# Self attention, every second step: scores taken again with the keys on the rows, exponential written in the turned form

**Profiler page.** The page is one execution under the profiler, slowest core; times in us unless marked ns, Lnnn a source line. Parts: engine busy times, 40 slices in busy tenths (PEclk is TensorE's granted clock), DMA queues, the critical chain, the costliest instruction groups (busy, mean ns, idle before and its releaser), DMA issues.

```text
span 513.6 us, 9169 instructions
## 1 busy us (share of the span) xinstructions
PE 479.3 (93%) x3308; PEld 324.2 (63%) x3308; DVE 262.4 (51%) x653; ACT 193.1 (38%) x481; POOL 151.3 (29%) x182
## 2 busy tenths in 40 slices
PE   8979899899999989999999998889899899999991
PEld 8548675355456657888888876667667574444441
DVE  3347663121223876556758885786733226224351
ACT  1323241111113445555556666889841123100000
POOL 2322106001106315613326333330010775001142
PEclk9889999999999999999999999999998999999997
DMA  5999996479976776994534443468370254011100
GB/s 138 238 252 267 354 370 227 144 295 382 394 256 201 247 216 206 255 274 161 164 113 140 155 130 113 145 193 282 102 239 1 77 159 113 12 56 38 28 16 20
DMA packets 56873, 92.13 MB, mean 179 GB/s; under 512 B 10077, under 2 KB 44389, under 8 KB 56828
## 3 DMA queue, kind: packets, MB, share of 16 engines
q1 hardware_dynamic: 50076, 78.87, 49.5%
q0 software_dynamic: 5776, 12.13, 7.6%
q10 hardware_dynamic: 976, 0.53, 0.5%
HBM read 73.42 MB, written 18.43 MB: 179 GB/s over the span
## 4 chain that ended last, share of the span: by engine, by line
PE 69%; DVE 10%; DMA 7%; issue 4%; ACT 3%; SPq 3%; POOL 2%; ACTq 0%; POOLq 0%; DVEq 0%
PE pb L1646 64%; DMA consts<-in_consts 2%; SPq L447 1%; DMA arena<-in_L_xattn_Wk 1%; DVE nmx L1451 1%; POOL xs_dram L709 1%; DMA qx_dram<-big_r 1%; DMA split<-qx_dram 1%; DVE prob L1458 1%; PE pb L1846 1%; DMA hN<-yt_dram 1%; DVE x L1338 1%; DVE hN L1186 1%; DVE nmx L1395 1%; PE pb L1955 1%
## 5 line engine op out<-in xcount | busy, mean ns | idle before, releaser
L1646 PE MATMUL pb<-split 128*100 128x362 f32 (+3 forms) x352 | 83.5, 319 | 2.6 <-DVE nmx L1395 1.6
L1646 PE MATMUL pb<-ring,big 128*116 (+1 forms) x232 | 76.8, 578 | 0.0
L1395 DVE TENSOR_REDUCE nmx<-pb 100x1 f32<-100x361 f32 x128 | 62.4, 527 | 23.8 <-PE pb L1646 22.4
L1646 PEld LDWEIGHTS pb<-split 128*100 128x100 f32 (+2 forms) x352 | 58.6, 176 | 11.1 <-DVE nmx L1395 4.3
L1646 PEld LDWEIGHTS pb<-ring,big 128*116 128x116 f32 (+1 forms) x232 | 31.2, 162 | 42.0 <-issue 40.9
L1052 ACT ACTIVATE big<-pb 121x400 f32<-121x400 f32 (+1 forms) x96 | 48.2, 505 | 18.1 <-PE pb L1646 15.4
L777 POOL TENSOR_TENSOR shift<-consts,nmx 100x400 fp32r<-100x400 f32 x32 | 28.3, 886 | 69.7 <-DVE nmx L1395 66.6
L1646 PE MATMUL pb<-hT,wgu 128*128 128x400 f32 (+1 forms) x112 | 33.9, 439 | 3.2 <-ACT tT L985 1.3
L1646 PE MATMUL pb<-shift 100*121 100x400 f32 (+1 forms) x96 | 34.4, 358 | 0.1
L689 POOL TENSOR_TENSOR rstd<-std,minus_half 100x2 f32<-100x2 f32 (+2 forms) x13 | 11.8, 906 | 69.9 <-DVE std L1487 36.9
L1646 PE MATMUL pb<-wdn,big 128*100 128x256 f32 x128 | 29.2, 380 | 1.3 <-DVE big L1524 1.3
(11 more groups left out here) (284 smaller groups left out, 851.4 us busy)
## 6 DMA issues: line engine op xcount, KB each, us to landing
ring<-in_L_ffn_gate_up_proj SPq DMA_DIRECT2D x12, 1024.0 KB, 9.9
split<-kx_dram SPq DMA_DIRECT2D x16, 724.0 KB, 5.2
ring<-in_L_ffn_down_proj SPq DMA_DIRECT2D x12, 512.0 KB, 8.1
kx_dram<-split POOLq DMA_DIRECT2D x16, 362.0 KB, 4.3
ctxbuf<-in_L_ffn_gate_up_proj SPq DMA_DIRECT2D x4, 1024.0 KB, 9.7
ring<-in_L_ffn_W_experts SPq DMA_DIRECT2D x4, 1024.0 KB, 10.1
ctxbuf<-in_ctxT SPq DMA_DIRECT2D x10, 361.0 KB
split<-qx_dram SPq DMA_DIRECT2D x32, 100.0 KB, 2.6
```

What stands on the lines that cost most here:

```text
L1395: nc.vector.tensor_reduce(nmx[:, t % 4, q:q + 1], PB[SB[n % 3]][0:T, 0:CTX], AX.X, ALU.max, negate=True) \
L1646: return nc.tensor.matmul(o, l, r, start=start, stop=stop)
```

**Starting point.**

| what | us |
| --- | --- |
| median of 3 runs | 515.99 (513.41 to 516.67) |
| span of the profiled execution | 513.6 |
| TensorE busy in the span | 479.3 |
| VectorE busy | 262.4 |
| ScalarE busy | 193.1 |
| GpSimd busy | 151.3 |

**Reference program.**

```python
q = (src @ Wq).reshape(Bb, Tt, H, DH).transpose(0, 2, 1, 3)
k = (src @ Wk_c @ Wk).reshape(Bb, Tt, H, DH).transpose(0, 2, 1, 3)
v = (src @ Wv_c @ Wv).reshape(Bb, Tt, H, DH).transpose(0, 2, 1, 3)
q = _apply_rope(q, sin, cos)
k = _apply_rope(k, sin, cos)
attn = jnp.einsum('bhqd,bhkd->bhqk', q, k) / np.sqrt(DH).astype(np.float32)
attn = jax.nn.softmax(attn, axis=-1)
sa = jnp.einsum('bhqk,bhkd->bhqd', attn, v)
```

**Modification.** In odd steps ScalarE's four exponentials and the four transposes are left out. GpSimd multiplies the identity by the negated maximum, giving a diagonal of 100 x 100 for each head. TensorE takes the scores again with the keys on the rows into the bank that held the transposes, and adds the maximum by a product of ones with the diagonals. ScalarE's copy out of that bank becomes an exponential. The score bank is free once the maximum is taken. The probabilities before turning, now of even steps alone, have two buffers in place of three. The loads that overwrite a slot of queries and keys, and the load of the experts' second weights, wait for the turned scores in place of the scores. GpSimd's work is put in a new order, with the diagonals between the parts of the rotation.

```diff
 ON_VECTOR = 4
 
 
-def direct(n):
+def twice(n):
     return n % 2 == 1
 
 
...
         wge = wflat[:, 3 * W:3 * W + KT * (2 + NX)].rearrange("p (k n) -> p k n", k=KT)
         avsb = sb("avsb", [128, 2, NG, T])
         kvcT = big[:, 912:912 + NT]
-        prob4 = prob[:].rearrange("t u n -> t (u n)")[:, 0:3 * 4 * T].rearrange("t (u n) -> t u n", u=3)
+        prob4 = prob[:].rearrange("t u n -> t (u n)")[:, 0:2 * 4 * T].rearrange("t (u n) -> t u n", u=2)
+        self_diag = sb("self_diag", [T, 2, 4 * T], f32r)
         pT4 = big[:, 2800:2800 + 4 * 4 * T].rearrange("p (u n) -> p u n", u=4)
         hidS = big[:, 0:FT * NT].rearrange("p (f t) -> p f t", f=FT)
         hidE = big[:, 0:FT * NS].rearrange("p (f t) -> p f t", f=FT)
...
             load_self(1)
             store_self(4)
             store_self(5)
-            sp.wait_ge(s("d_s"), 2 * NG)
+            sp.wait_ge(s("d_pt"), 2 * NG)
             load_self(2)
             store_self(6)
             store_self(7)
-            sp.wait_ge(s("d_s"), 4 * NG)
+            sp.wait_ge(s("d_pt"), 4 * NG)
             load_self(3)
             for i, n in enumerate(("L1_ffn_W_shared_in", "L1_ffn_W1_shared")):
                 sp.dma_start(wgu2[:, i], A[n].rearrange("(k p) n -> p k n", p=128)).then_inc(s("ld_we"), 16)
-            sp.wait_ge(s("d_s"), NB * NG)
+            sp.wait_ge(s("d_pt"), NB * NG)
             for f in range(FT):
                 sp.dma_start(w2[:, f], A["L1_ffn_W2_experts"][:, 128 * f:128 * f + 128, :].rearrange("e p d -> p e d")) \
                     .then_inc(s("ld_down0"), 16)
...
                     last = clear_keys(0, SQW // 2 * (t - 20), SQW // 2 * (t - 19))
                     if t == 23:
                         last.then_inc(s("filled"), 1)
+
+            def self_minus_max(n):
+                pool.wait_ge(s("d_max"), n + 1)
+                if n >= 4:
+                    pool.wait_ge(s("d_pt"), n - 3)
+                nc.gpsimd.tensor_tensor(self_diag[:, n // 2 % 2].rearrange("t (h q) -> t h q", h=4),
+                                        ident[0:T, 0:T].unsqueeze(1).to_broadcast([T, 4, T]),
+                                        nmx[:, n % 4, 0:4].unsqueeze(2).to_broadcast([T, 4, T]), ALU.mult) \
+                    .then_inc(s("d_diag"), 1)
+
+            self_minus_max(1)
             pool.wait_ge(s("c_st"), NJ * NQUAD)
             clear_keys(1, 0, 2 * SQW).then_inc(s("filled"), 1)
             times_cos(4)
+            self_minus_max(3)
             inverse_root("d", only=3)
+            self_minus_max(5)
             low_part(4)
             times_cos(5)
+            self_minus_max(7)
+            self_minus_max(9)
             low_part(5)
+            self_minus_max(11)
             times_cos(6)
+            self_minus_max(13)
             times_cos(7)
             low_part(6)
+            self_minus_max(15)
             low_part(7)
-            inverse_root("e")
+            for n in range(17, NB * NG, 2):
+                self_minus_max(n)
+                if n == 27:
+                    inverse_root("e", only=0)
+            inverse_root("e", only=1)
+            inverse_root("e", only=2)
 
             pool.wait_ge(s("n_hN"), NB * (turn("e") + 1))
             pool.wait_ge(s("b_xs"), NB + 1)
...
                 act.wait_ge(s("d_pt"), m + 1)
                 if m >= 4:
                     act.wait_ge(s("d_av"), m - 3)
-                nc.scalar.activation(pT4[0:T, m % 4, :], PB[2 + m % 2][0:T, 0:4 * T], ACT.Copy).then_inc(s("d_ptsb"), 1)
+                nc.scalar.activation(pT4[0:T, m % 4, :], PB[2 + m % 2][0:T, 0:4 * T],
+                                     ACT.Exp if twice(m) else ACT.Copy).then_inc(s("d_ptsb"), 1)
 
 
             def d_sums_copy(b):
...
                 if n >= 2:
                     d_probs_copy(n - 2)
                 high_parts(NQUAD + n)
-                act.wait_ge(s("d_max"), n + 1)
-                if direct(n):
-                    if n >= 3:
-                        act.wait_ge(s("d_pt"), n - 2)
-                    for q in range(4):
-                        last = nc.scalar.activation(prob4[:, n % 3, T * q:T * q + T], PB[SB[n % 3]][0:T, T * q:T * q + T], ACT.Exp,
-                                                    bias=nmx[:, n % 4, q:q + 1])
-                    last.then_inc(s("d_p"), 1)
-                else:
-                    nc.scalar.activation(prob4[:, n % 3, :], prob4[:, n % 3, :], ACT.Exp).then_inc(s("d_p"), 1)
+                if not twice(n):
+                    act.wait_ge(s("d_max"), n + 1)
+                    nc.scalar.activation(prob4[:, n // 2 % 2, :], prob4[:, n // 2 % 2, :], ACT.Exp).then_inc(s("d_p"), 1)
                 if g == 2 and b >= 1:
                     d_sums_copy(b - 1)
                 if g == 3 and b >= 3:
...
                 if n < 4:
                     dve.wait_ge(s("c_diag"), NQUAD - 3 + n)
                 sc4 = PB[SB[n % 3]][0:T, 0:4 * T].rearrange("p (h t) -> p h t", h=4)
-                if n >= 4 and direct(n - 4):
-                    dve.wait_ge(s("d_p"), n - 3)
+                if n >= 4 and twice(n - 4):
+                    dve.wait_ge(s("d_diag"), (n - 4) // 2 + 1)
                 top = nc.vector.tensor_reduce(nmx[:, n % 4, 0:4], sc4, AX.X, ALU.max, negate=True)
-                if direct(n):
+                if twice(n):
                     top.then_inc(s("d_max"), 1)
                 else:
                     link(top)
-                    if n >= 3:
-                        dve.wait_ge(s("d_pt"), n - 2)
-                    nc.vector.tensor_tensor(prob4[:, n % 3, :].rearrange("t (h k) -> t h k", h=4), sc4,
+                    if n >= 4:
+                        dve.wait_ge(s("d_pt"), n - 3)
+                    nc.vector.tensor_tensor(prob4[:, n // 2 % 2, :].rearrange("t (h k) -> t h k", h=4), sc4,
                                             bc(nmx[:, n % 4, 0:4], T), ALU.add).then_inc(s("d_max"), 1)
 
             for t in range(AHEAD):
...
                 if n < 3:
                     pe.wait_ge(s("c_max"), 4 * NQUAD)
                 else:
-                    pe.wait_ge(s("d_p" if direct(n - 3) else "d_max"), n - 2)
+                    pe.wait_ge(s("d_max"), n - 2)
                 at = T * (b % 2)
                 for u in range(2):
                     last = mm(PB[SB[n % 3]][0:T, 2 * T * u:2 * T * u + 2 * T], self_q[slot][:, 2 * g + u, at:at + T],
                               self_k[slot][:, :, 2 * g + u, at:at + T], True, True)
                 last.then_inc(s("d_s"), 1)
+
+            def self_shifted(n):
+                b, g = n // NG, n % NG
+                slot, at = b // 2 % 2, T * (b % 2)
+                for q in range(4):
+                    u, odd = q // 2, q % 2
+                    mm(PB[2 + n % 2][0:T, T * q:T * q + T], self_k[slot][:, odd, 2 * g + u, at:at + T],
+                       self_q[slot][:, 2 * g + u, at:at + T], q == 0, False)
+                pe.wait_ge(s("d_diag"), n // 2 + 1)
+                mm(PB[2 + n % 2][0:T, 0:4 * T], ones_r[:, 0:T], self_diag[:, n // 2 % 2, :], False, True).then_inc(s("d_pt"), 1)
 
             def shifted_scores(t, j):
                 b, g, n = t // NG, t % NG, KEYS_OF[j]
...
                     self_scores(n)
                 if 2 <= n <= 4 * NB + 1:
                     m = n - 2
-                    pe.wait_ge(s("d_p"), m + 1)
                     if m >= 2:
                         pe.wait_ge(s("d_ptsb"), m - 1)
-                    for q in range(4):
-                        last = nc.tensor.transpose(PB[2 + m % 2][0:T, T * q:T * q + T], prob4[:, m % 3, T * q:T * q + T],
-                                                   ident[0:T, 0:T])
-                    last.then_inc(s("d_pt"), 1)
+                    if twice(m):
+                        self_shifted(m)
+                    else:
+                        pe.wait_ge(s("d_p"), m // 2 + 1)
+                        for q in range(4):
+                            last = nc.tensor.transpose(PB[2 + m % 2][0:T, T * q:T * q + T],
+                                                       prob4[:, m // 2 % 2, T * q:T * q + T], ident[0:T, 0:T])
+                        last.then_inc(s("d_pt"), 1)
                 for m in (n - 4, n - 3) if n >= 4 and n % 2 == 0 else ():
                     bq, g2 = m // 4, m % 4
                     pe.wait_ge(s("d_ptsb"), m + 1)
```

More of the change, by code:

```diff
@@ L417, in build @@
                   "c_diag", "c_st", "c_p", "c_av", "c_avsb", "c_turn", "c_att", "c_attT", "c_y", "c_res"]
-        names += ["d_kvc", "d_kvcsb", "d_k", "d_ksb", "d_swap", "d_cos", "d_rot", "d_v", "d_vsb", "d_s", "d_max", "d_p",
+        names += ["d_kvc", "d_kvcsb", "d_k", "d_ksb", "d_swap", "d_cos", "d_rot", "d_v", "d_vsb", "d_s", "d_max", "d_p", "d_diag",
                   "d_pt", "d_ptsb", "d_av", "d_att", "d_y", "d_x2", "d_sq",
```

**Forecast.** The prediction took TensorE and ScalarE as both nearly full in the self attention's 32 steps: of 16.9 us off ScalarE perhaps 7 return before TensorE binds, less 3.2 added to TensorE, about 4 us gained. It predicted 512.0 us, range 505 to 519.

**Effect.** Change in run time: +0.92%.

The changed kernel takes 519.81 us (median of 4 runs, 518.12 to 520.65); the kernel before, run beside it, 515.69 us (513.41 to 516.67). The ratio is 1.0092, 95% interval 1.0059 to 1.0124: slower by nearly 1%. The span of the profiled execution is 516.3 us against 513.6.

The account below looks back on a forecast made before the run.

Parts of the forecast that it names:

- GpSimd gains 16 products of 0.91 us where it was mostly idle: Self attention's steps: GpSimd's products with the identity, 0.91 us each, stand in place of the exponentials' 1.05 us.
- Of 16.9 us taken off ScalarE perhaps 7 come back: Every second self attention step: sixty-four exponentials leave ScalarE, 16.9 us; perhaps 7 us is regained before TensorE binds.
- TensorE gains 0.2 us for each odd step: Four transposes go, four score products and one of 400 columns come; 0.2 us more each such step, 3.2 in all.
- The wait itself hardly shortens: Between maximum and transposes: GpSimd's 0.91 us replaces 1.05, but only the ones product follows; the score bank frees after the maximum.
- The strongest way to the other side: Score products cost TensorE twice the estimate and GpSimd's rotations delay its diagonals, so TensorE waits; 521 us; slower's chance 0.18.

**Why the prediction was wrong.**

The forecast was 512 us, 4 us faster; the kernel became slower, by a ratio of 1.0092 (1.0059 to 1.0124), 4 to 5 us.

The main cause: the 16 products with the identity on GpSimd hold up VectorE where both work on SBUF. Added alone to the kernel before, with nobody reading them, they cost a ratio of 1.0089 (1.0059 to 1.0118), the whole loss. Left out of the changed kernel, with diagonals of zeros, they leave 1.0019 (0.9987 to 1.0052); written by ScalarE instead, 1.0023 (0.9993 to 1.0052). GpSimd's other work changed its order together with the products each time, and its order alone was not run. Two terms of the forecast failed: it put the products' effect on VectorE at nothing, and the 7 us that freed ScalarE time would give back did not come.

Point by point:

- *GpSimd gains 16 products of 0.91 us where it was mostly idle.* Here the sum failed. The products took 0.86 us and were never late for TensorE, so as work on GpSimd they were free, as the prediction had them. What was left out is what they do to VectorE: one product with the sines went from 0.57 to 2.77 us behind the diagonal and two GpSimd operations of the rotation, and four other places grew by 0.6 to 1.5 us; net, 4.9 us of VectorE time, of which some 4 reached the 32 maxima; these lost 5.0 us from first to last, the rest while TensorE's clock was low. Of the 2.77 us only the first 0.36 are spent behind the diagonal itself; the two rotation operations run in the kernel before too, but there VectorE's operation came ahead of them. "Mostly idle" held from 356 to 364 us, where GpSimd did nothing; from 308 to 348 us, where the large stretches fell, GpSimd was busy for 1.57 to 3.33 us of each 8. The trace of before already held hints: an addition of the rotation that takes 0.57 us took 1.19 beside a GpSimd operation, and two scalings took 1.27 us beside a product of the same kind for the attention over the context, 0.76 later. The Trainium skill, "SBUF — State Buffer", section "SBUF: two separate sides", calls the port pair that VectorE and GpSimd share an exclusive lock: whichever of a GpSimd operation and a VectorE operation in a two-port mode or with two SBUF inputs (the latter only against a GpSimd operation that reads SBUF) starts first keeps it for the whole instruction. The trace agrees in both directions: with VectorE 0.05 us ahead, its 0.57 us stayed and GpSimd's product took 1.42 us; with GpSimd ahead, VectorE took 2.77. It agrees too that a maximum read from PSUM beside a diagonal kept its 0.57 us. It goes beyond the one instruction in that VectorE's operation, under way from 340.60 us, came behind two GpSimd operations that started after it, at 340.92 and 341.90; there the measurement decides.
- *Of 16.9 us taken off ScalarE perhaps 7 come back.* None did. With the four exponentials of odd steps made into one in the kernel before, and VectorE's maximum there taken over the four heads together, 7.4 us less ScalarE time gave a ratio of 0.9992 (0.9956 to 1.0027). The prediction took a busy share of 7.81 in 8 us for a bound, and TensorE's short waits for waits on the probabilities. In the trace of before TensorE's weight loads stood idle 0.2 us for these exponentials in the whole stage, ahead of the transposes, and 0.5 us for the copies of the turned probabilities; the other waits ended on other work. With less to do, ScalarE waited longer: 7.2 us in place of 4.5 for VectorE before the exponentials of even steps, 3.3 in place of 1.5 for the transposes before the copies.
- *TensorE gains 0.2 us for each odd step.* It is less. In a stretch of steady steps after the change the four products and the product of ones start at 357.40 us and the next work at 357.94, 0.54 us; the four transposes that they replace take 0.44 from start to start (358.30 to 358.74). That is 0.1 us, 1.6 us in all, and the run with the diagonals written by ScalarE had these products with no loss that can be told from none.
- *The wait itself hardly shortens.* That held: TensorE stood idle 0.0 us before the products of ones, and the steps kept the pace of before where nothing held VectorE up: eight steps took 11.4 us after (355.98 to 367.40) and 11.5 before (352.27 to 363.77).
- *The strongest way to the other side, 521 us: dear products on TensorE, and GpSimd's rotations that delay its diagonals.* The time was close, the mechanism was not. The two kinds of GpSimd work did collide in order, but the one that waited was VectorE's operation beside them, not TensorE for a diagonal.

About 1 us of the 5.0 lost in the stage came while TensorE's clock was low. After TensorE had idled 2.51 us for VectorE, until 345.46 us, its granted clock was 0.50 from 347 to 350 us, the lower of its two levels (1.2 in place of 2.4 GHz), and four transposes at 347.40 us took 0.87 us in place of 0.51. From the 17th to the 18th of the 32 maxima it took 2.76 us, and 1.72 before. In the profiled execution with the products added alone, TensorE idled 2.22 us at the same place, the clock stayed at 1.00 there (it was 0.50 from 327 to 329 us instead), and these two maxima lie 1.72 us apart; so the idle time did not bring the low clock each time, and what brings it was not isolated. Over the whole executions the clock is not the cause of the loss: the profiled execution of the changed kernel had a mean of 0.988, that of before 0.983. And among executions with a mean of 0.990 or more, the kernel with the products alone took 515.9 us on average (3 executions), the kernel before beside it 511.7 (21), the one with diagonals of zeros 511.7 (6).

What stays open is which engine limits the steady steps. Taking 7.4 us off ScalarE shortened the stretch of the maxima by 0.5 us; adding some 5.4 us to TensorE, by products with the values taken twice, lengthened it by 1.6 us, at a ratio of 1.0038 (0.9995 to 1.0080), which is inconclusive. In these traces neither moves it one for one; that several engines share the bound is an inference, not shown.

**What to carry to other kernels.**

Before work moves to an idle GpSimd, look in the timeline at what VectorE does on SBUF in the same microseconds: the price may stand in VectorE's rows and not in GpSimd's, and it grows when several GpSimd operations follow each other without a gap (here 2.77 us behind three, 1.21 behind one). A cheap test is to add the moved work alone, with no reader. And before counting on time freed on a busy engine, free it alone: 7.4 us freed on an engine busy for 7.81 of 8 us gave nothing that could be measured here.

**What the runs showed of the hardware that was not expected.**

A VectorE operation behind GpSimd did not get its turn between two GpSimd operations: from 340.60 us it waited out the rest of the diagonal (to 340.96), a product (to 341.95) and a subtraction (to 342.94) and ended 0.43 us later, 2.77 us for an operation of 0.57. In the kernel before with the products added alone, the same row of three gave the same 2.77 us. And a VectorE operation with one input tensor in SBUF was stretched as well: two scalings of 256 columns took 2.27 us beside GpSimd's diagonal and subtraction, 0.76 in the kernel before, where only the end of a subtraction ran beside them.
